# Graph layers with one attention layer: the two biases of the attention layer as one row added to the residual

## The chip, the cores and the metric

The kernel runs on one core of a Trainium2 chip. A core has TensorE (PE: matmuls, transposes; its results go to PSUM), VectorE (DVE), ScalarE (ACT) and GpSimd (POOL), each with its own instruction stream, and SyncE (SP), which issues the large DMAs. Streams meet only at semaphores. The metric is device time of one execution in microseconds.

## The reference, cut to what matters

32 graphs of 256 nodes with 384 features pass four layers; layers 0, 2 and 3 are graph attention layers (called GAT below), layer 1 is a six-head masked attention. Each layer ends in `x = layernorm(x + layer(x))`. Layer 1 computes

```python
q = _heads(seq_inputs @ Wq + bq)
k = _heads(seq_inputs @ Wk + bk)
v = _heads(seq_inputs @ Wv + bv)
scores = jnp.einsum('bhqd,bhkd->bhqk', q, k) / np.sqrt(HEAD_SIZE)
bias = jnp.where(graph_mask, 0.0, NEG)[:, None]
probs = jax.nn.softmax(scores + bias, axis=-1)
ctx = jnp.einsum('bhqk,bhkd->bhqd', probs, v)
return ctx @ Wf + bf
```

The rows of `probs` sum to one, so `bv` passes the softmax unchanged and the layer's result holds `bv @ Wf + bf` as a constant row.

## The kernel before, in words

A graph's 256 nodes lie in two tiles of 128 partitions (t = 0, 1), its 384 features in three chunks (k). A matmul in near-float32 precision is three f16 matmuls: high part by high part, high by low, low by high (`project_part`, L262 to L264). Graphs alternate between two sets of buffers, so the kernel has two kinds of steps in turn; a hardware loop (`pipeline`, L583) repeats a pair of them.

In the attention layer one step (`att_step`) handles three graphs at once: g, whose six heads are scored and summed; n, the next one, whose Q, K and V are projected; and b, the one before, whose result is projected by Wf and added to the residual. The order on each engine is written out by hand:

- TensorE (its `att_step`): project_q(n) in three parts between transposes of the probabilities of heads 0 and 1, transpose of b's attention result (`transpose_att`, instructions on L278), attend(g, 0), scores, project_k(n), and then the six parts of project_v(n) and of project_out(b) between transposes of the probabilities (L868), `attend` (L880) and `score_pair` (L857). Part t of V ends in a bias matmul (L256 into `ps_h`), and part t of the output in another (L256 into `ps_t`): the bias row in three f16 parts times a row of ones. That makes four bias matmuls a step.
- VectorE: for each head `max_scores` adds the mask (L1459) and writes the negated row maximum, 128 x 2 values, with a `tensor_scalar` on L1464 (`neg_max`). ScalarE needs it for the exponentials of that head (L1195), and TensorE transposes those. Near the step's end VectorE splits V (L1475) behind ScalarE's high part (L1188), finds the maxima of heads 0 and 1 of n, adds the residual (`add_residual`, L1499), takes the statistics (L286) and divides g's result into `att_flat` (L1487), which TensorE's next transpose waits for.
- GpSimd: `split_q(n)` (L1697, L1699), `split_k(n)` (L1708, L1710), `normalise(b)` (L304 to L312). `split_k` waits for VectorE's `keep_k` (L1448), `normalise` for the statistics.
- SyncE loads the residual of g (`load_res`, L544) when the residual of the graph two before has been read.

`gat_to_att` is the border step from layer 0 into layer 1, `prepare_rows` makes the bias rows of a layer on VectorE one layer ahead.

Of the kernel before, what the change touches and what calls it, by code (L numbers as in the profile page):

```python
# [28 lines left out]
P = 128  # L29
WSCALE = 64.0  # L30
# [74 lines left out]
def residual_graph_layers(nc, a, out):  # L105
    f32, f16, bf16, u8 = mybir.dt.float32, mybir.dt.float16, mybir.dt.bfloat16, mybir.dt.uint8
    ALU, ACT, AX = mybir.AluOpType, mybir.ActivationFunctionType, mybir.AxisListType
    B, N, C = a["x"].shape
# [20 lines left out]
    with ctx:  # L129
# [27 lines left out]
        row_hi = sb("row_hi", [4, C], f16)  # L157
        bias_row = sb("bias_row", [P, 2, C], f16)
        pick_row = sb("pick_row", [P, 2, P], f16)
        bias_col = sb("bias_col", [P, 2, KC])  # L160
        minus_half = sb("minus_half", [P, NT])
        w_scale_col = sb("w_scale_col", [P, NT, HEADS, 1])
# [276 lines left out]
        atthi_ready = Signal(sem("atthi_ready"), B, (ATT,))  # L439
        attlo_ready = Signal(sem("attlo_ready"), B, (ATT,))  # L440
        out_ready = Signal(sem("out_ready"), B, (ATT,), NT)

        def weights_of(name):
# [41 lines left out]
        def load_rows(sp, layer):  # L486
            if layer > 0:
                sp.wait_ge(rows_ready, layer)
            for i, r in enumerate(rows_of(layer)):
                for q in range(2):  # L490
                    row = 2 * i + q
                    sp.dma_start(row_in[row:row + 1, :].rearrange("o (h e) -> o h e", e=r.shape[-1]), r)\
                        .then_inc(small_loaded, 16)
            if layer == ATT:
                sp.dma_start(bias_col[:, 0, :], a[f"L{layer}_gnn_bq"]).then_inc(small_loaded, 16)
                sp.dma_start(bias_col[:, 1, :], a[f"L{layer}_gnn_bk"]).then_inc(small_loaded, 16)
            else:
                sp.dma_start(w_score[:, 0, :], a[f"L{layer}_gnn_wsrc"]).then_inc(small_loaded, 16)
                sp.dma_start(w_score[:, 1, :], a[f"L{layer}_gnn_wdst"]).then_inc(small_loaded, 16)

        def prepare_rows(dve, layer):
            def chain(ins):

                count["prep"] += 1
                ins.then_inc(prep_step, 1)
                dve.wait_ge(prep_step, count["prep"])

            dve.wait_ge(small_loaded, 16 * (N_CONSTANTS + (layer + 1) * N_ROWS))

            if layer != ATT:  # L510
                chain(nc.vector.tensor_scalar(row_in[:, :], row_in[:, :], row_pq[:, 4:5], None, ALU.add))
            chain(nc.vector.tensor_scalar(row_in[:, :], row_in[:, :], WSCALE, None, ALU.mult))
            chain(nc.vector.tensor_copy(row_hi[:, :], row_in[:, :]))
            chain(nc.vector.tensor_scalar(row_in[:, :], row_in[:, :], row_pq[:, 0:1], None, ALU.mult))
            chain(nc.vector.scalar_tensor_tensor(bias_row[0:4, layer % 2], row_hi[:, :], row_pq[:, 1:2],
                                                 row_in[:, :], op0=ALU.mult, op1=ALU.add))
            if layer == ATT:
                last = nc.vector.tensor_scalar(bias_col[:, 0, :], bias_col[:, 0, :], 1.0 / DH ** 0.5, None, ALU.mult)
            else:
                for i in range(2):  # L520
                    w = w_score[:, i, :].rearrange("p (k o) -> p k o", o=1).to_broadcast([P, KC, HEADS])
                    last = nc.vector.tensor_tensor(score_mat[:, layer % 2, :, i * HEADS:(i + 1) * HEADS],
                                                   head_of[:, :, :], w, ALU.mult)
            last.then_inc(rows_ready, 1)
# [65 lines left out]
        with nc.Block() as block:  # L590
# [48 lines left out]
            def _(pe):  # L639
# [198 lines left out]
                def project_v(g, t, k):  # L838
                    if t == 0 and k == 0:
                        pe.wait_ge(k_ready.sem, k_ready.at(g))  # L840
                    project_part(slot_of[ATT, WV], x_hi[:, g.p], x_lo[:, g.p], t, k, True)
                    if k == KC - 1:
                        last = add_bias(ps_h[:, t, 0:C], g.layer, 0)
                        if t == NT - 1:
                            last.then_inc(v_ps_ready.sem, 1)

                def score_pair(g, j):

# [42 lines left out]
                def project_out(g, t, k):  # L891
                    if t == 0 and k == 0:
                        pe.wait_ge(attlo_ready.sem, attlo_ready.at(g))
                    project_part(slot_of[ATT, WF], att_hi, att_lo, t, k, True, ps_t)
                    if k == KC - 1:
                        add_bias(ps_t[:, t, 0:C], g.layer, 1).then_inc(out_ready.sem, 1)

                def project_out_all(g):
                    for t in range(NT):
# [51 lines left out]
                def first(g):  # L951
# [16 lines left out]
                    values(g.next())  # L968
                    gat_step(g)

                def gat_to_att(g):

                    n, ahead = g.next(), g.next().next()
                    for i in range(HEADS):
                        if i == 0:
                            pe.wait_ge(w_lo_ready, splits_until(ATT, WF))
                            pe.wait_ge(rows_ready, ATT + 1)
                            pe.wait_ge(lo_ready.sem, lo_ready.at(n))
                            pe.wait_ge(gate_t_ready.sem, gate_t_ready.at(g))
                            project(slot_of[ATT, WV], x_hi[:, n.p], x_lo[:, n.p], n.layer, bias=0)\  # L980
                                .then_inc(v_ps_ready.sem, 1)
                        elif i == 4:
                            pe.wait_ge(w_lo_ready, splits_until(ATT, WK))
                            pe.wait_ge(v_ready.sem, v_ready.at(n))
                            project_T(n, slot_of[ATT, WQ], range(KC)).then_inc(q_ps_ready.sem, 1)
                        elif i == 8:
                            project_k(n, range(KC))
                        elif i == 10:
                            transpose_x(ahead)
                        if i + 2 < HEADS:  # L990
                            broadcast_scores(g, i + 2)
                        if i % HALF == 0:
                            start_half(g, i // HALF)
                        sum_head(g, i)
# [48 lines left out]
            def _(act):  # L1043
# [221 lines left out]
                def gat_to_att(g):  # L1265
# [7 lines left out]
                    act.wait_ge(gate_ps_ready.sem, gate_ps_ready.at(g))  # L1273
                    split_weights_hi(act, ATT, WQ)
                    split_weights_hi(act, ATT, WK)
                    keep_v_hi(n)
                    act.wait_ge(rows_ready, ATT + 1)
                    keep_q(n)
# [50 lines left out]
            def _(dve):  # L1329
# [164 lines left out]

                def add_residual(g):
                    dve.wait_ge(out_ready.sem, out_ready.at(g))
                    dve.wait_ge(res_loaded.of(g), res_loaded.at(g))
                    dve.wait_ge(normed.sem, normed.at(g.prev()))
                    nc.vector.scalar_tensor_tensor(y[:, :, :], ps_t[:, :, 0:C], 1.0 / WSCALE, x_res[:, g.p],  # L1499
                                                   op0=ALU.mult, op1=ALU.add).then_inc(y_ready.sem, 1)  # L1500
# [134 lines left out]
            def _(pool):  # L1635
# [66 lines left out]
                def split_k(g):  # L1702

                    pool.wait_ge(k_ready.sem, k_ready.at(g))
                    if is_gat(g.prev()):
# [4 lines left out]
                    nc.gpsimd.tensor_tensor(kT[g.p][:, 1], qk_raw[:, :, :], kT[g.p][:, 0], ALU.subtract)\  # L1710
                        .then_inc(k_split.sem, 1)

                def offloaded_weights(g, h):

                    pool.wait_ge(over_ready.sem, over_ready.at(g, OFFLOADED.index(h) + 1))
# [53 lines left out]
                def att_step(g):  # L1769
# [3 lines left out]
                        gat_back(b)  # L1773
                    split_q(n)
                    split_k(n)
                    normalise(b)

                def att_to_gat(g):
                    n, b = g.next(), g.prev()
                    scale_values(n)  # L1780
                    gate_values(n)
                    normalise(b)
                    keep_gvals_lo(n)
# [62 lines left out]
```

## Time and profile before

| | |
|---|---|
| three runs, us | 2419.47, 2419.49, 2424.51; median 2419.49 |
| profiled execution | 2419.69 us, of which the span of the trace is 2417.9 |
| busy over the span | PE 95%, DVE 87%, ACT 61%, POOL 57% |
| mean granted TensorE clock | 0.985 of full speed |

Times in rows are counted from the span's start. The attention layer lies between about 590 and 1330 us. A timeline row gives the start, the duration, the engine and line, what is written from what, and in brackets the idle time before it with what ended it. A duration of a matmul reaches from its first column to its modelled end; the distance from one start to the next is what the engine spends on it.

### The profile page before, as it was taken

Reading aid. Unit: us, or ns where it says so; the run is one execution under the profiler, and the core shown is the slowest. Engines: PE = TensorE matmul, PEld = TensorE weight load, DVE = VectorE, ACT = ScalarE, POOL = GpSimd, SP = SyncE. Lnnn points to the kernel's source line nnn. Section 1 sums busy time; section 2 is a strip of 40 time slices with the busy share of each in tenths; the row PEclk is TensorE's granted clock in tenths of the full one; section 3 lists DMA queues with packets and bytes.
Section 4 is the critical chain, followed back from the end, with each engine's and each line's share of the span. In section 5 each row is a group of like instructions: output and inputs, shape, how many; then the busy total and the mean of one; then the engine's idle time right before and its main releaser. Section 6 shows DMA issues by size and latency. Waiting matters only on the chain.

```text
span 2417.9 us, 73002 instructions
## 1 busy us (share of the span) xinstructions
PE 2302.0 (95%) x26624; PEld 1812.5 (75%) x26624; DVE 2114.3 (87%) x4620; ACT 1468.8 (61%) x2603; POOL 1374.4 (57%) x1329
## 2 busy tenths in 40 slices
PE   7899999996999999999997989999999999999995
PEld 5677877875777777777775767877877877887884
DVE  5999999997777778777876899999999999999997
ACT  4566666664666666666665556666666666666663
POOL 2677677675333333333332457777677677677676
PEclk9999999998999999999999999999999999999998
DMA  2322222222212112111211222222222222222221
GB/s 66 97 83 69 77 82 68 78 82 63 64 56 62 49 54 62 53 51 60 62 49 41 85 64 70 76 83 69 77 82 70 79 83 67 80 81 66 81 79 52
DMA packets 149890, 167.76 MB, mean 69 GB/s; under 512 B 45222, under 2 KB 149808, under 8 KB 149808
## 3 DMA queue, kind: packets, MB, share of 16 engines
q1 hardware_dynamic: 114992, 158.25, 21.2%
q10 hardware_dynamic: 34816, 8.40, 1.5%
q8 instruction: 53, 0.87, 0.1%
q14 instruction: 29, 0.24, 0.0%
HBM read 115.09 MB, written 50.33 MB: 68 GB/s over the span
## 4 chain that ended last, share of the span: by engine, by line
PE 61%; DVE 10%; issue 4%; ACT 1%; POOL 1%; DVEq 0%; ACTq 0%; POOLq 0%
PE ps_o L739 8%; PE ps_b L715 7%; PE ps_h L262 6%; PE ps_h L263 6%; PE ps_h L264 6%; PE ps_t L278 5%; PE ps_o L730 4%; PE ps_t L675 4%; PE ps_b L868 3%; PE ps_b L857 2%; PE ps_h L817 2%; PE ps_h L256 2%; PE ps_o L880 2%; DVE masked L1459 2%; DVE stats L286 1%
## 5 line engine op out<-in xcount | busy, mean ns | idle before, releaser
L1359 DVE SCALAR_TENSOR_TENSOR buf_a<-ps_b,mask 128x512 f16<-128x512 f32 x1152 | 765.7, 682 | 48.8 <-PE ps_b L715 40.9
L739 PEld LDWEIGHTS ps_o<-buf_b,buf_a 128*128 128x128 f16 x9216 | 414.1, 98 | 85.7 <-DVE buf_a L1359 3.8
L739 PE MATMUL ps_o<-buf_b,buf_a 128*128 128x66 f16 x9216 | 451.1, 193 | 3.3 <-DVE buf_a L1359 3.3
L262 PE MATMUL ps_h<-w_hi,x_hi 128*128 128x384 f16 x1338 | 437.8, 327 | 11.9 <-DVE x_lo L1332 9.1
L715 PE MATMUL ps_b<-s_parts,pick 128*128 128x256 f16 x2304 | 440.9, 273 | 4.0 <-DVE buf_a L1359 3.7
L264 PE MATMUL ps_h<-w_hi,x_lo 128*128 128x384 f16 x1338 | 437.8, 327 | 0.0
L263 PE MATMUL ps_h<-w_lo,x_hi 128*128 128x384 f16 x1338 | 437.6, 327 | 0.0
L1195 ACT ACTIVATE probs<-masked,neg_max 128x256 f32<-128x256 f32 x384 | 173.4, 501 | 159.5 <-DVE neg_max L1464 156.4
L715 PEld LDWEIGHTS ps_b<-s_parts,pick 128*128 128x128 f16 x2304 | 203.4, 98 | 79.4 <-DVE buf_a L1359 4.9
L1060 ACT ACTIVATE x_hi<-ps_t 128x768 f16<-128x768 f32 x128 | 103.8, 811 | 185.2 <-PE ps_t L278 183.4
L1688 POOL TENSOR_TENSOR buf_b<-buf_g,buf_b 128x792 f16<-128x792 f32 x96 | 157.4, 1640 | 96.1 <-ACT buf_b L1104 96.1
L304 POOL TENSOR_TENSOR var_eps<-mean_var,eps_whole 128x2 f32<-128x2 f32 x32 | 7.4, 231 | 334.2 <-DVE mean_var L298 334.2
L264 PEld LDWEIGHTS ps_h<-w_hi,x_lo 128*128 128x128 f16 x1338 | 131.2, 98 | 87.8 <-issue 1.7
L730 PE MATMUL ps_o<-buf_b,neg_adj 128*128 128x198 f16 x1536 | 171.7, 254 | 19.2 <-DVE buf_e L1376 19.1
L1665 POOL TENSOR_TENSOR y<-buf_d,x_res 128x768 f32<-128x768 f32 x96 | 180.5, 1880 | 14.8 <-POOL buf_d L1661 13.4
L1459 DVE CUSTOM_DVE_ANT_0 masked<-ps_b,neg_mask 128x256 f32<-128x256 f32 x384 | 146.8, 419 | 48.0 <-issue 47.1
L1469 DVE TENSOR_TENSOR probsT<-ps_b,probsT 128x512 f16<-128x512 f32 x192 | 126.3, 684 | 68.9 <-ACT probsT L1202 68.8
L320 ACT ACTIVATE x_out<-y,shift,rstd 128x384 f32<-128x384 f32 x256 | 165.1, 693 | 23.6 <-POOL shift L312 23.6
L1655 POOL TENSOR_TENSOR buf_d<-buf_d,x_plus 128x768 f32<-128x768 f32 x96 | 173.9, 1811 | 4.5 <-DVE buf_d L1394 4.5
L1661 POOL TENSOR_TENSOR buf_d<-buf_d,buf_c 128x768 f32<-128x768 f32 x96 | 174.5, 1818 | 0.6
L817 PE MATMUL ps_h<-x_hi,w_hi 128*128 128x256 f16 x576 | 159.0, 276 | 11.6 <-DVE v_sb L1475 11.6
L1064 ACT ACTIVATE th<-ps_h 128x768 f32<-128x768 f32 x96 | 77.8, 811 | 144.7 <-PE ps_h L264 144.7
(127 smaller groups left out, 5628.0 us busy)
## 6 DMA issues: line engine op xcount, KB each, us to landing
x_kept<-x_out SPq DMA_DIRECT2D x96, 384.0 KB, 2.7
x_in<-x_kept SPq DMA_DIRECT2D x96, 384.0 KB, 3.4
x_res<-x_kept SPq DMA_DIRECT2D x96, 384.0 KB, 3.2
x_in<-in_x SPq DMA_DIRECT2D x32, 384.0 KB, 3.5
x_res<-in_x SPq DMA_DIRECT2D x32, 384.0 KB, 3.2
out_x<-x_out SPq DMA_DIRECT2D x32, 384.0 KB, 2.5
mask<-in_adjT ACTq DMA_DIRECT2D x96, 64.0 KB, 2.0
pick<-s_parts SPq DMA_DIRECT2D x192, 6.0 KB
```

What stands on the lines that cost most here:

```text
L262: nc.tensor.matmul(dst, x_part, w_hi[:, w, k, :], start=(k == 0), stop=False)
L263: nc.tensor.matmul(dst, x_part, w_lo[:, w, k, :], start=False, stop=False)
L264: return nc.tensor.matmul(dst, x_rest, w_hi[:, w, k, :], start=False, stop=(k == KC - 1 and not more))
L715: last = nc.tensor.matmul(ps_b[:, h % 2, m * N:(m + 1) * N], pick[:, g.p, h, m * P:(m + 1) * P], s_parts[:, g.p, :], start=True, stop=True)
L730: nc.tensor.matmul(sums[:, t, :, 1, :], neg_adj[:, g.p, m, t * P:(t + 1) * P], vals[g.p][:, r, m, heads, EV:2 * EV], start=(m == 0 and r = ...
L739: last = nc.tensor.matmul(sums[:, t, h % HALF].rearrange("p r e -> p (r e)"), w_att[:, h % NW, m, t * P:(t + 1) * P], vals[g.p][:, r, m, h ...
L817: last = nc.tensor.matmul(qk_ps[:, e, :], w[:, slot, k, e * P:(e + 1) * P], x[:, g.p, k, :], start=(k == 0 and n == 0), stop=(k == KC - 1 ...
L1359: nc.vector.scalar_tensor_tensor(w_att[:, h % NW], ps_b[:, h % 2, :].rearrange("p (m n) -> p m n", m=NT), 0.0, mask[:, g.p], op0=ALU.is_lt ...
L1459: last = nc.vector.tensor_tensor_reduce(masked[:, h % 2, t, :], ps_b[:, h % 2, t * N:(t + 1) * N], neg_mask[g.p][:, t, :], 1.0, -3e38, ALU ...
L1655: nc.gpsimd.tensor_tensor(z_flat, z_exp, x_plus[:, :, :], ALU.subtract)\
L1661: nc.gpsimd.tensor_tensor(z_exp, z_flat, gate4[:, g.p], ALU.mult)\
L1665: nc.gpsimd.tensor_tensor(y[:, :, :], z_exp, x_res[:, g.p], ALU.add).then_inc(y_ready.sem, 1)
```

## The change

The bias matmuls of project_v and project_out are gone; their last ordinary matmul signals instead. Once, in the border step, TensorE computes `bv @ Wf + bf` (nine matmuls and one bias matmul into `ps_t`), ScalarE copies it to `att_bias`, and from then on GpSimd adds this row to the residual of each graph (`bias_residual`), after `split_k` and ahead of `normalise`. VectorE's `add_residual` waits for that instead of for the load. The fp16 parts of `bv` that this takes are loaded and prepared in layer 0. Allocations and semaphores are left out here.

```diff
@@ load_rows, prepare_rows (layer 1 only)
+                sp.dma_start(bv_col[:, :], a[f"L{layer}_gnn_bv"].rearrange("(k p) -> p k", p=P),
+                             allow_slow_non_contiguous=True).then_inc(small_loaded, 16)
...
+            if layer == ATT:
+                wide = bv_col[:, :].rearrange("p (k o) -> p k o", o=1).to_broadcast([P, KC, P])
+                chain(nc.vector.tensor_copy(bv_parts[:, 0], wide))
+                chain(nc.vector.tensor_tensor(bv_parts[:, 1], wide, bv_parts[:, 0], ALU.subtract))
@@ -838,11 +849,9 @@ project_v
-                    project_part(slot_of[ATT, WV], x_hi[:, g.p], x_lo[:, g.p], t, k, True)
-                    if k == KC - 1:
-                        last = add_bias(ps_h[:, t, 0:C], g.layer, 0)
-                        if t == NT - 1:
-                            last.then_inc(v_ps_ready.sem, 1)
+                    last = project_part(slot_of[ATT, WV], x_hi[:, g.p], x_lo[:, g.p], t, k, False)
+                    if k == KC - 1 and t == NT - 1:
+                        last.then_inc(v_ps_ready.sem, 1)
@@ -891,9 +900,9 @@ project_out
-                    project_part(slot_of[ATT, WF], att_hi, att_lo, t, k, True, ps_t)
+                    last = project_part(slot_of[ATT, WF], att_hi, att_lo, t, k, False, ps_t)
                     if k == KC - 1:
-                        add_bias(ps_t[:, t, 0:C], g.layer, 1).then_inc(out_ready.sem, 1)
+                        last.then_inc(out_ready.sem, 1)
@@ -968,6 +977,15 @@ TensorE, new
+                def project_bias():
+
+                    dst = ps_t[:, 0, 0:C]
+                    for k in range(KC):
+                        for part, w in ((0, w_hi), (0, w_lo), (1, w_hi)):
+                            nc.tensor.matmul(dst, bv_parts[:, part, k, :], w[:, slot_of[ATT, WF], k, :],
+                                             start=(k == 0 and part == 0 and w is w_hi), stop=False)
+                    add_bias(dst, ATT, 1).then_inc(bias_ps_ready, 1)
@@ -977,8 +995,9 @@ TensorE, gat_to_att
-                            project(slot_of[ATT, WV], x_hi[:, n.p], x_lo[:, n.p], n.layer, bias=0)\
+                            project(slot_of[ATT, WV], x_hi[:, n.p], x_lo[:, n.p], n.layer)\
                                 .then_inc(v_ps_ready.sem, 1)
+                            project_bias()
...
                         elif i == 10:
+                            pe.wait_ge(bias_kept, 1)
                             transpose_x(ahead)
@@ -1273,6 +1293,8 @@ ScalarE, gat_to_att
+                    act.wait_ge(bias_ps_ready, 1)
+                    nc.scalar.activation(att_bias[:, :], ps_t[:, 0, 0:C], ACT.Copy, scale=1.0 / WSCALE).then_inc(bias_kept, 1)
                     keep_v_hi(n)
@@ -1494,7 +1516,7 @@ VectorE, add_residual
-                    dve.wait_ge(res_loaded.of(g), res_loaded.at(g))
+                    dve.wait_ge(res_biased.sem, res_biased.at(g))
@@ -1710,6 +1732,14 @@ GpSimd
+                def bias_residual(g):
+
+                    if g.is_number(0):
+                        pool.wait_ge(bias_kept, 1)
+                    pool.wait_ge(res_loaded.of(g), res_loaded.at(g))
+                    row = att_bias[:, :].rearrange("p (o c) -> p o c", o=1).to_broadcast([P, NT, C])
+                    nc.gpsimd.tensor_tensor(x_res[:, g.p], x_res[:, g.p], row, ALU.add).then_inc(res_biased.sem, 1)
@@ -1773,10 +1803,12 @@ GpSimd, att_step and att_to_gat
                     split_k(n)
+                    bias_residual(g)
                     normalise(b)
 
                 def att_to_gat(g):
                     n, b = g.next(), g.prev()
+                    bias_residual(g)
                     scale_values(n)
```

GpSimd, first step of the loop's pair in the attention layer, before (registers and branches stand as ISA, REGISTER_ALU):

```order
L1697 TENSOR_TENSOR qT<-qk_raw,one 128x768
L1699 TENSOR_TENSOR qT<-qk_raw,qT 128x768
L1708 TENSOR_TENSOR kT<-qk_raw,one 128x768
L1710 TENSOR_TENSOR kT<-qk_raw,kT 128x768
L303 REGISTER_ALU
L304 TENSOR_TENSOR var_eps<-mean_var,eps_whole 128x2
```

The same place after the change; its lines are numbered some 22 higher:

```order
L1719 TENSOR_TENSOR qT<-qk_raw,one 128x768
L1721 TENSOR_TENSOR qT<-qk_raw,qT 128x768
L1730 TENSOR_TENSOR kT<-qk_raw,one 128x768
L1732 TENSOR_TENSOR kT<-qk_raw,kT 128x768
L1739 ISA
L1741 TENSOR_TENSOR x_res<-x_res,att_bias 128x768
L306 REGISTER_ALU
L307 TENSOR_TENSOR var_eps<-mean_var,eps_whole 128x2
```

One operation of 768 columns now stands directly behind the second half of `split_k`.

TensorE in the same loop, before, from the last probabilities' transpose to the scores of the next graph:

```order
L868 MATMUL ps_b<-ident,probs 128x128 x4
L262 MATMUL ps_t<-w_hi,att_parts 128x384
L263 MATMUL ps_t<-w_lo,att_parts 128x384
L264 MATMUL ps_t<-w_hi,att_parts 128x384
L256 MATMUL ps_t<-bias_row,pick_row 128x384
L262 MATMUL ps_h<-w_hi,x_hi 128x384
L263 MATMUL ps_h<-w_lo,x_hi 128x384
L264 MATMUL ps_h<-w_hi,x_lo 128x384
L256 MATMUL ps_h<-bias_row,pick_row 128x384
```

And after:

```order
L877 MATMUL ps_b<-ident,probs 128x128 x4
L265 MATMUL ps_t<-w_hi,att_parts 128x384
L266 MATMUL ps_t<-w_lo,att_parts 128x384
L267 MATMUL ps_t<-w_hi,att_parts 128x384
L265 MATMUL ps_h<-w_hi,x_hi 128x384
L266 MATMUL ps_h<-w_lo,x_hi 128x384
L267 MATMUL ps_h<-w_hi,x_lo 128x384
```

The two L256 are gone; the other two of a step go in the same way.

## Rows read from the trace of the kernel before

**Rows 1.** Stretch 660 to 1320, most of the attention layer: us, busy per engine, clock, DMA.
```profile
660.00:1320.00 660.00, 627.19 (x6858) 481.49 (x6856) 509.21 (x1625) 413.63 (x786) 216.49 (x231) 0.99 0.18 55
```

**Rows 2.** Chain that ended last, 903 to 935: start us, us, what.
```profile
907.31 0.97 DVE y L1499
...
908.30 1.02 DVE stats L286 x2
...
910.22 0.97 DVE att_flat L1487
...
911.30 0.87 PE ps_t L278 x6
```

**Rows 3.** Timeline of TensorE, one step: start us, us, line, tiles, [idle before].
```profile
920.89 0.33 PE L256 MATMUL ps_h<-bias_row,pick_row 128*128 128x384 f16 x1
...
923.80 0.60 PE L868 MATMUL ps_b<-ident,probs 128*128 128x128 f32 x4
...
924.73 0.33 PE L256 MATMUL ps_t<-bias_row,pick_row 128*128 128x384 f16 x1
...
925.38 0.33 PE L256 MATMUL ps_h<-bias_row,pick_row 128*128 128x384 f16 x1
...
928.23 0.33 PE L256 MATMUL ps_t<-bias_row,pick_row 128*128 128x384 f16 x1
...
933.08 0.87 PE L278 MATMUL ps_t<-ident,att_flat 128*128 128x128 f32 x6 [0.34 <-DVE att_flat L1487]
```

**Rows 4.** Timeline behind the V projection: ScalarE, VectorE.
```profile
925.74 0.81 ACT L1188 ACTIVATE v_sb<-ps_h 128x768 f16<-128x768 f32 x1 [0.70 <-PE ps_h L256]
...
926.58 0.96 DVE L1475 SCALAR_TENSOR_TENSOR v_sb<-ps_h,v_sb 128x768 f16<-128x768 f32 x1 [0.82 <-ACT v_sb L1188]
```

**Rows 5.** Timeline at 664 (GpSimd, VectorE); then one line of the groups.
```profile
664.69 1.64 POOL L1699 TENSOR_TENSOR qT<-qk_raw,qT 128x768 f16<-128x768 f32 x1
...
664.78 1.58 DVE L1464 TENSOR_SCALAR neg_max<-row_max 128x2 f32<-128x2 f32 x1
...
L1464 DVE TENSOR_SCALAR neg_max<-row_max 128x2 f32<-128x2 f32 x192 | 63.1, 329 | 6.7
```

**Rows 6.** Timeline of GpSimd and VectorE, same step.
```profile
919.65 1.64 POOL L1710 TENSOR_TENSOR kT<-qk_raw,kT 128x768 f16<-128x768 f32 x1
...
921.32 0.17 DVE L1464 TENSOR_SCALAR neg_max<-row_max 128x2 f32<-128x2 f32 x1
...
922.28 0.17 DVE L1464 TENSOR_SCALAR neg_max<-row_max 128x2 f32<-128x2 f32 x1
...
931.92 0.20 POOL L304 TENSOR_TENSOR var_eps<-mean_var,eps_whole 128x2 f32<-128x2 f32 x1 [10.63 <-DVE mean_var L298]
```

**Rows 7.** Groups by line: mean ns of GpSimd operations of 768 columns.
```profile
L1655 POOL TENSOR_TENSOR buf_d<-buf_d,x_plus 128x768 f32<-128x768 f32 x96 | 173.9, 1811 | 4.5 <-DVE buf_d L1394 4.5
...
L1697 POOL TENSOR_TENSOR qT<-qk_raw,one 128x768 f16<-128x768 f32 x32 | 47.0, 1468 | 38.6 <-ACT qk_raw L1181 38.6
```

**Rows 8.** Timeline of GpSimd, two operations in a row.
```profile
597.76 1.84 POOL L1665 TENSOR_TENSOR y<-buf_d,x_res 128x768 f32<-128x768 f32 x1
...
599.55 1.48 POOL L1697 TENSOR_TENSOR qT<-qk_raw,one 128x768 f16<-128x768 f32 x1
```

**Rows 9.** Timeline of the step after: VectorE, ScalarE, TensorE.
```profile
935.93 1.44 DVE L1464 TENSOR_SCALAR neg_max<-row_max 128x2 f32<-128x2 f32 x1
...
937.40 1.80 ACT L1195 ACTIVATE probs<-masked,neg_max 128x256 f32<-128x256 f32 x4 [0.81 <-DVE neg_max L1464]
...
938.36 0.65 PE L868 MATMUL ps_b<-ident,probs 128*128 128x128 f32 x4 [0.24 <-ACT probs L1195]
```

**Rows 10.** Timeline of SyncE: the load of the residual.
```profile
908.44 0.37 SPq L544 DMA_DIRECT2D x_res<-x_kept  x1
```

**Rows 11.** Timeline of VectorE at the border into the attention layer.
```profile
556.79 0.69 DVE L1359 SCALAR_TENSOR_TENSOR buf_a<-ps_b,mask 128x512 f16<-128x512 f32 x1 [1.70 <-PE ps_b L715]
```

**Rows 12.** Timeline of VectorE, preparing the bias rows.
```profile
104.69 0.35 DVE L513 CAST row_hi<-row_in 4x384 f16<-4x384 f32 x1
```

More of the change, by code:

```diff
@@ L159, in residual_graph_layers @@
         pick_row = sb("pick_row", [P, 2, P], f16)
+        bv_col = sb("bv_col", [P, KC])
+        bv_parts = sb("bv_parts", [P, 2, KC, P], f16)
+        att_bias = sb("att_bias", [P, C])
         bias_col = sb("bias_col", [P, 2, KC])
@@ L441, in residual_graph_layers @@
         out_ready = Signal(sem("out_ready"), B, (ATT,), NT)
+        res_biased = Signal(sem("res_biased"), B, (ATT,))
+        bias_ps_ready, bias_kept = sem("bias_ps_ready"), sem("bias_kept")
         def weights_of(name):
@@ L506, in chain @@
                 dve.wait_ge(prep_step, count["prep"])
-            dve.wait_ge(small_loaded, 16 * (N_CONSTANTS + (layer + 1) * N_ROWS))
-            if layer != ATT:
+            dve.wait_ge(small_loaded, 16 * (N_CONSTANTS + (layer + 1) * N_ROWS + (layer >= ATT)))
+            if layer == ATT:
+                wide = bv_col[:, :].rearrange("p (k o) -> p k o", o=1).to_broadcast([P, KC, P])
+                chain(nc.vector.tensor_copy(bv_parts[:, 0], wide))
+                chain(nc.vector.tensor_tensor(bv_parts[:, 1], wide, bv_parts[:, 0], ALU.subtract))
+            else:
                 chain(nc.vector.tensor_scalar(row_in[:, :], row_in[:, :], row_pq[:, 4:5], None, ALU.add))
```

## Prediction

> **What bounds the kernel now.** I read the windows by stage first, because the change touches one layer alone. Over the attention layer TensorE is busy 627 of 660 us, VectorE 509, GpSimd 216, and the granted clock is 0.99 [rows 1]. So TensorE sets the pace nearly everywhere, and GpSimd looks idle enough for one more operation. The chain of waits shows where TensorE does not set it: in each step the chain leaves TensorE, runs through VectorE's residual add, its statistics and the division into att_flat, and comes back at the transpose of att_flat at 911.30 [rows 2]. The next such transpose, at 933.08, again waited for att_flat [rows 3]. I call this start T. A step thus has two stretches: from T to the last V matmul, paced by TensorE, and from there to the next T, paced by ScalarE's and VectorE's split of V and what stands behind it [rows 4].
>
> **What is removed.** The starts of the two bias matmuls at 924.73 and 925.38 lie 0.65 us apart with four matmuls of one size to that distance [rows 3], so one costs 0.163 us of TensorE. A step has four [rows 3]: V tile 0 (920.89), output tile 0 (924.73), V tile 1 (925.38), output tile 1 (928.23). The first three lie ahead of the end of V, from which VectorE's stretch starts, and would give 3 x 0.163 = 0.49 us a step. The fourth lies in VectorE's stretch: TensorE only reaches T earlier and waits 0.163 us longer for att_flat. So even with nothing against it the change takes 0.49 us off a step, not 0.65.
>
> **What is added in each step.** GpSimd gets one addition of 768 f32 columns behind split_k. The trace has no such operation with a row repeated over the tiles; the nearest rows are the plain f32 subtraction in place at 1.81 us and, with an operand of stride zero inside, 1.47 us [rows 7]. I take 1.81, since here the inner 384 columns are all read, and keep 1.47 for the range; above, I allow 2.1 for the row that is not there. As time of GpSimd it is hidden: normalise, queued behind it, sat idle 10.63 us before its statistics came [rows 6], and split_q of the next step stands behind that. Its own wait, the load of x_res, was issued at 908.44 [rows 10], more than 12 us before. The added wait of add_residual, with the statistics and the division queued behind it on VectorE, costs nothing either: the row was added one step earlier.
>
> What is not hidden is what a running GpSimd operation does to VectorE's neg_max. At 664.78 neg_max of 128 x 2 values began 0.09 us behind the start of GpSimd's operation (664.69 + 1.64 = 666.33) and took 1.58 us, to 666.36; where nothing ran beside it, it took 0.17 [rows 5, 6]. Over 192 of them the mean is 329 ns [rows 5], which is 192 x 0.16 = 31 us of such holding before the change, one neg_max in nearly every step, under split_q. So this VectorE instruction is held until the GpSimd operation ends. The Trainium skill (SBUF — State Buffer, section Who interferes with whom) says so as a rule: VectorE and GpSimd share one pair of ports, an instruction that takes it keeps it to its end, the other is blocked entirely, and `tensor_scalar` is among those that can ask for both ports. The trace agrees, with the 1.58 us. By that rule the change makes the layer slower; without it, faster.
>
> Where does the new operation meet neg_max? split_k's second half ends at 919.65 + 1.64 = 921.29, and neg_max of head 4 starts at 921.32, that of head 5 at 922.28 [rows 6]: now both just miss it. GpSimd starts an operation whose waits are met about 0.05 us before the recorded end of the one ahead: 599.55 against 597.76 + 1.84 = 599.60 [rows 8]. So the new one starts at 921.24, some 0.08 us ahead of neg_max of head 4, and holds it to 921.24 + 1.81 + 0.02 = 923.07 in place of 921.49.
>
> From there I follow the chain with the one step where head 2 was held: neg_max ended at 935.93 + 1.44 = 937.37, and the transpose of its probabilities started at 938.36, 0.99 us later; four exponentials took 1.80 us, 0.94 for a head with the gap [rows 9]. Head 4's transpose cannot start before 923.07 + 0.99 = 924.06. Head 5's neg_max needs some 0.89 us of VectorE behind head 4's (923.96), but ScalarE is busy with head 4 to 923.10 + 0.94 = 924.04, then with head 5 to 924.98; its transpose starts at about 925.01. It started at 923.80 [rows 3]. That is 1.21 us late. The V bias of tile 0 was ahead of it and vanishes in this wait. Behind it two removed matmuls still count (output tile 0, V tile 1): minus 0.33. And TensorE's longer wait at T lets split_q, and all that hangs on it, run about 0.08 us earlier against T: half of the 0.163 above, the other half being spent on waiting for the last probabilities. The end of V, and with it T, moves by 1.21 - 0.33 - 0.08 = +0.80 us a step.
>
> **What is added once.** At the border TensorE gets ten matmuls less two bias matmuls, 8 x 0.163 = 1.30 us, ahead of a broadcast that VectorE waited 1.70 us for [rows 11]: I count all of it. ScalarE's copy and its wait there lie beside two weight splits of VectorE, which keep_v_lo follows anyway; the wait of TensorE ahead of transpose_x comes long after that copy. In layer 0 VectorE prepares two f16 parts of bv, 384 columns each; the cast of 384 columns took 0.35 us, with its gap 0.38 [rows 12], so 0.8 us, on an engine that TensorE waits for there. The extra small DMA is loaded two steps ahead: nothing. The first and the last attention steps have another order; I count them at nothing, between minus 0.65 us (four bias matmuls) and plus 1.6 (one held neg_max each).
>
> **Sum.** Both parts of a full step, V of the next graph and the output of the last, stand in 30 steps (graphs 1 to 30): 30 x 0.80 = 24.0; with 1.3 and 0.8 that is +26.1 us. On the profiled execution's 2419.69 us this gives 2445.8, say 2446; the median of the runs, 2419.49, differs by 0.2 us only.
>
> **Rivals.**
> - The ports don't matter here: neg_max runs beside the new operation, for example because that reads too little at a time to keep VectorE out. Then 30 x 0.49 = 14.7 us are won, 2.1 spent once: 2407. For it: TensorE is the busiest engine, and in most steps five of six neg_max run undisturbed. Against it: the hold at 664.78, by an operation of the same kind, to that operation's end. Chance 0.11.
> - VectorE wins the race for head 4, and only head 5 is held. The margin of 0.08 us is smaller than the one seen, 0.09 [rows 5]. Then the new operation runs from about 921.49 to 923.30, neg_max of head 5 ends at 923.32, and its transpose starts at 923.32 + 0.03 + 0.94 + 0.07 = 924.36, 0.56 late: 0.56 - 0.33 - 0.08 = +0.15 a step, 30 x 0.15 + 2.1 = 6.6 us: 2426. It decides wherever neg_max reaches the port first; if it does in every second step, the time is halfway, 2436. Chance 0.18 for the two.
> - The hold is longer than I count, because the new operation takes more than 2.1 us or a late head 5 drags the scores of the next graph as well: each 0.3 us is 9 us, so 2455 and more. Chance 0.05.
> - The change does what it says without this meeting, or costs and gains cancel: 2415 to 2424. Nothing in the rows points there. Chance 0.04.
>
> **Numbers.** The forecast, neg_max of head 4 held in nearly every step, has the rest, 0.62. With 1.47 us in place of 1.81 a step costs 0.46 and the time is 2436; with 2.1 us it is 1.09 and 2455. The range 2424 to 2456 holds the forecast and most of the second rival. What a measurement of this kernel can tell from no change is 0.2%, 4.8 us: faster 0.11, within 0.05, slower 0.84.
>
> **What would show it.** In the changed profile: no L256 rows from the attention steps; the added row's operation at 1.5 to 2 us directly behind split_k; neg_max with two held instructions a step in place of one, its mean rising from 329 ns to near 590 (192 x 0.17 plus 31 steps of 1.6 us more); TensorE waiting about 1.3 us for probabilities at the transpose of head 4; a longer step, by 0.8 us, with a busy share of TensorE below 627 in 660. I am wrong if neg_max of heads 4 and 5 stays at 0.17 us while the new operation runs, or if TensorE's wait there does not appear; and wrong in size if the operation takes other than 1.8 us or the held one is head 5 alone.

## The result: 1.1% slower, and the profile after

The changed kernel takes 2448.61 us (median of five runs, 2447.14 to 2450.58) against 2419.49 before (five runs, 2419.46 to 2424.51): ratio 1.0112, 95% interval 1.0101 to 1.0124. The forecast was 2446. Its profiled execution has a span of 2445.3 us, 27.4 more than before.

Windows of the changed kernel over the stretch of [rows 1] (length, busy per engine in the order PE, PE loads, VectorE, ScalarE, GpSimd, then clock, DMA share, GB/s):

```profile
660.00:1320.00 660.00, 601.88 (x6629) 457.83 (x6629) 541.82 (x1599) 400.67 (x769) 262.59 (x254) 1.00 0.18 54
```

TensorE is busy 25 us less in this window than in [rows 1], which means that it stood idle for 58.1 us in place of 32.8. VectorE gained 33, though the change gave it nothing to do in this layer. The groups by line say where (busy us, mean ns | idle before, releaser):

```profile
L1215 ACT ACTIVATE probs<-masked,neg_max 128x256 f32<-128x256 f32 x384 | 172.7, 501 | 202.8 <-DVE neg_max L1486 202.3
L877 PE MATMUL ps_b<-ident,probs 128*128 128x128 f32 x768 | 119.9, 279 | 43.0 <-ACT probs L1215 41.5
...
L1486 DVE TENSOR_SCALAR neg_max<-row_max 128x2 f32<-128x2 f32 x192 | 109.7, 571 | 6.7
...
L1741 POOL TENSOR_TENSOR x_res<-x_res,att_bias 128x768 f32<-128x768 f32 x32 | 57.8, 1807 | 0.0
```

neg_max (L1486, before L1464) went from a mean of 329 ns [rows 5] to 571, 46.6 us in all. TensorE now waits 43.0 us ahead of the transposes of the probabilities; the same group of before, from its answer by line:

```profile
L868 PE MATMUL ps_b<-ident,probs 128*128 128x128 f32 x768 | 118.3, 277 | 8.2 <-ACT probs L1195 8.0
```

One step in the timeline of the changed kernel (start, duration, engine, line):

```profile
906.15 1.65 POOL L1721 TENSOR_TENSOR qT<-qk_raw,qT 128x768 f16<-128x768 f32 x1
...
906.51 1.31 DVE L1486 TENSOR_SCALAR neg_max<-row_max 128x2 f32<-128x2 f32 x1
...
912.37 1.65 POOL L1732 TENSOR_TENSOR kT<-qk_raw,kT 128x768 f16<-128x768 f32 x1
913.98 1.81 POOL L1741 TENSOR_TENSOR x_res<-x_res,att_bias 128x768 f32<-128x768 f32 x1
...
914.04 1.76 DVE L1486 TENSOR_SCALAR neg_max<-row_max 128x2 f32<-128x2 f32 x1
...
915.84 1.80 ACT L1215 ACTIVATE probs<-masked,neg_max 128x256 f32<-128x256 f32 x4 [3.97 <-DVE neg_max L1486]
...
916.53 0.17 DVE L1486 TENSOR_SCALAR neg_max<-row_max 128x2 f32<-128x2 f32 x1
...
916.80 0.66 PE L877 MATMUL ps_b<-ident,probs 128*128 128x128 f32 x4 [1.19 <-ACT probs L1215]
```

Read it from top to bottom. The addition begins at 913.98, 0.04 us ahead of the recorded end of split_k (912.37 + 1.65 = 914.02). neg_max of head 4 comes 0.06 us later and ends at 915.80, 0.01 to 0.03 behind the addition (913.98 + 1.81 = 915.79). ScalarE starts its exponentials then, and TensorE, which had nothing else to do, waits 1.19 us. neg_max of head 5, at 916.53, is free again. This meeting is there 31 times, with a mean of 1.73 us for neg_max; in each, neg_max ends 23 to 27 ns behind the addition.

The step, from T to T over 20 steps, first before the change, then after:

```profile
754.76 0.87 PE L278 MATMUL ps_t<-ident,att_flat 128*128 128x128 f32 x6 [0.34 <-DVE att_flat L1487]
...
1200.56 0.87 PE L278 MATMUL ps_t<-ident,att_flat 128*128 128x128 f32 x6 [0.34 <-DVE att_flat L1487]
```

```profile
765.24 0.87 PE L281 MATMUL ps_t<-ident,att_flat 128*128 128x128 f32 x6 [0.45 <-DVE att_flat L1509]
...
1226.65 0.87 PE L281 MATMUL ps_t<-ident,att_flat 128*128 128x128 f32 x6 [0.46 <-DVE att_flat L1509]
```

445.80 / 20 = 22.29 us became 461.41 / 20 = 23.07: +0.78 a step.

Where the 27.4 us of the two profiled executions arose is seen by laying the same instruction of both side by side: ScalarE's split of a graph's x, the first behind each stage, with its start before, after, and the shift.

| up to | before | after | shift | gained in the stage |
|---|---|---|---|---|
| the first loads of layer 0 | 7.31 | 8.73 | +1.42 | +1.4 |
| ahead of preparing layer 1 | 92.55 | 94.05 | +1.51 | +0.1 |
| layer 1's weights and rows prepared | 118.72 | 122.38 | +3.66 | +2.15 |
| through the border step | 585.03 | 590.04 | +5.00 | +1.3 |
| through the attention layer | 1328.80 | 1357.40 | +28.61 | +23.6 |
| layer 3's weights prepared | 1420.82 | 1448.09 | +27.27 | -1.3 |
| last graph | 2361.72 | 2389.01 | +27.29 | 0.0 |

### The profile page after: what moved, and what is told of

Its sections match the earlier page's. It is cut to its first block, busy times and chain, and to the rows that moved or that the text cites. A ratio compares the mean times of both kernels' runs of the same rounds, so it can differ in the third digit from the quotient of the medians.

```text
span 2445.3 us, 72817 instructions
## 1 busy us (share of the span) xinstructions
PE 2290.5 (94%) x26506; PEld 1797.3 (73%) x26506; DVE 2160.1 (88%) x4622; ACT 1462.3 (60%) x2604; POOL 1431.4 (59%) x1361
## 4 chain that ended last, share of the span: by engine, by line
PE 48%; DVE 16%; issue 9%; ACT 1%; POOL 1%; DVEq 0%; ACTq 0%; POOLq 0%
PE ps_o L750 7%; PE ps_b L726 7%; PE ps_h L265 5%; PE ps_h L267 5%; PE ps_h L266 5%; PE ps_o L741 4%; PE ps_t L686 4%; PE ps_t L281 4%; DVE probsT L1491 3%; DVE masked L1481 3%; DVE neg_max L1486 2%; PE ps_h L259 2%; DVE qk_raw L1470 2%; PE ps_b L877 2%; DVE stats L289 1%
## 5 line engine op out<-in xcount | busy, mean ns | idle before, releaser
L323 ACT ACTIVATE x_out<-y,shift,rstd 128x384 f32<-128x384 f32 x256 | 165.2, 693 | 23.6 <-POOL shift L315 23.6
```

## The experiments

Theory: the addition costs time only because neg_max, a VectorE instruction of 0.17 us, is held to the addition's end. Rivals: GpSimd's operation costs the same wherever it runs; or the removal of the matmuls itself disturbs TensorE. All twelve kernels and their steps (T of the ninth step, T twenty steps later, a twentieth of the difference) stand in the table at the end of this section. The kernel before was timed beside them each time; its medians were 2420.87, 2421.58 and 2423.22, so ratios are the safer comparison.

**The addition later (e1_later).** GpSimd waits for neg_max of head 5, which opens some 5 us without a neg_max.

```diff
                     pool.wait_ge(res_loaded.of(g), res_loaded.at(g))
+                    pool.wait_ge(max_ready.sem, max_ready.at(g, MH))
```

> Everything of the change stays; GpSimd's addition of the bias row additionally waits until VectorE has written neg_max of head 5, so that it runs in the stretch of some 5 us in which no neg_max is issued. Theory (the cost is neg_max of head 4 held by the running addition): the hold of 1.75 us goes, neg_max of heads 4 and 5 take 0.17 us, TensorE's wait ahead of head 4's transposes goes, and the step gets 0.49 us shorter than before the change (three of four removed bias matmuls): 2419.5 - 30 x 0.49 + what is spent once (1.3 at the border, 1 to 4 us in layer 0) = 2407 to 2411. Rival 1, any GpSimd operation of this length costs VectorE or ScalarE the same wherever it runs: stays near 2448. Rival 2, the removal of the bias matmuls itself disturbs the order on TensorE: above 2425.

2404.87 us, ratio 0.9930 (0.9916 to 0.9944): 44 us below the changed kernel by starting one operation 1.3 us later (1.21 behind the start of neg_max of head 4, in place of 0.06 ahead of it). Its timeline, GpSimd and VectorE:

```profile
919.44 0.17 DVE L1486 TENSOR_SCALAR neg_max<-row_max 128x2 f32<-128x2 f32 x1
920.40 0.17 DVE L1486 TENSOR_SCALAR neg_max<-row_max 128x2 f32<-128x2 f32 x1
...
920.65 1.82 POOL L1742 TENSOR_TENSOR x_res<-x_res,att_bias 128x768 f32<-128x768 f32 x1 [1.25 <-DVE neg_max L1486]
```

Heads 4 and 5 take 0.17 us again, and the addition starts behind both. Both rivals fall. The time is 2 us under the range expected, because the step fell by 0.63 us and not 0.49 (below).

**Another form of neg_max (e2_reduce).** The addition stays where the change put it.

```diff
-                    nc.vector.tensor_scalar(neg_max[:, h % 2, :], row_max[:, h % 2, :], -1.0, None, ALU.mult)\
-                        .then_inc(max_ready.sem, 1)
+                    nc.vector.tensor_reduce(neg_max[:, h % 2, :], row_max[:, h % 2, :].rearrange("p (t o) -> p t o", o=1),
+                                            AX.X, ALU.max, negate=True).then_inc(max_ready.sem, 1)
```

> The addition stays where the change put it, directly behind split_k; VectorE writes neg_max by another instruction, a negated maximum over one element (tensor_reduce, same 128 x 2 values), in place of the tensor_scalar. Theory (it is the form of this instruction, one that may take both port pairs, which is held): no neg_max is held any more, all 192 near 0.2 us, those under split_q too, and the time is at or below that of the late addition: 2400 to 2410. Rival 1, any VectorE instruction that reads and writes SBUF is held while GpSimd works: mean of neg_max stays near 570 ns, time near 2448. Rival 2, the hold goes but the new form costs more by itself (0.1 us on six heads, in part on the path): 2410 to 2425.

2401.99 us, ratio 0.9919 (0.9906 to 0.9932). Its timeline, then the group:

```profile
913.06 1.82 POOL L1741 TENSOR_TENSOR x_res<-x_res,att_bias 128x768 f32<-128x768 f32 x1
...
913.41 0.15 DVE L1486 TENSOR_REDUCE neg_max<-row_max 128x2 f32<-128x2 f32 x1
914.37 0.15 DVE L1486 TENSOR_REDUCE neg_max<-row_max 128x2 f32<-128x2 f32 x1
```

```profile
L1486 DVE TENSOR_REDUCE neg_max<-row_max 128x2 f32<-128x2 f32 x192 | 29.7, 155 | 6.7
```

The addition runs from 913.06 to 914.88, two neg_max begin and end inside it, and none of 192 is held. GpSimd works as long as before; so it is not its work that costs, but the held instruction. Where the step of the late addition was 21.66 us, this one's is 21.41: the holds under split_q, which the kernel before had too, are gone as well.

**No addition (e3_no_add).** GpSimd's operation is left out, and with it the two biases; VectorE waits for the load as before.

```diff
-                    dve.wait_ge(res_biased.sem, res_biased.at(g))
+                    dve.wait_ge(res_loaded.of(g), res_loaded.at(g))
...
                     split_k(n)
-                    bias_residual(g)
                     normalise(b)
...
```

> GpSimd's addition is left out, and with it the two biases of the attention layer; the rest of the change stays (no bias matmuls, the row computed once at the border). Theory: the four removed matmuls give 0.49 us a step, 14.7 us in all, less 3 to 5 us spent once: 2408 to 2411, with a step of 21.80 us on average. If all four removed matmuls count (0.65 a step): 2403 to 2406. If a removed matmul gives nothing because TensorE is not what bounds the step: 2423. neg_max as before the change: mean 330 ns.

2402.99 us, ratio 0.9934 (0.9919 to 0.9948), step 21.67 us, the same as with the late addition: there the addition is free. Taking the four matmuls out is worth 22.29 - 21.67 = 0.62 us a step, nearly their full 0.65, where the forecast had 0.49.

**The addition alone (e4_add_only).** The bias matmuls of the attention steps are put back, so that the biases are added twice; of the edit, the part in project_out:

```diff
...
-                    last = project_part(slot_of[ATT, WF], att_hi, att_lo, t, k, False, ps_t)
+                    project_part(slot_of[ATT, WF], att_hi, att_lo, t, k, True, ps_t)
                     if k == KC - 1:
-                        last.then_inc(out_ready.sem, 1)
+                        add_bias(ps_t[:, t, 0:C], g.layer, 1).then_inc(out_ready.sem, 1)
```

> The addition on GpSimd stays and the bias matmuls of the attention steps are put back as before, so that the biases are added twice. Theory: the hold of head 4 moves the transposes of head 5 by 1.21 us; the removed matmuls had given back 0.33 us behind them, the 0.16 ahead of them vanishes in the wait, 0.08 came by an earlier split_q; so with the matmuls back a step costs 1.21 us more than before, 23.50 us on average: 2419.5 + 36 + 4 = 2460. Rival, matmuls and hold simply add (0.77 measured for the whole change plus 4 x 0.163): 1.42 a step, 2466. Rival, removal gave nothing: near 2448.

2464.49 us, ratio 1.0176 (1.0163 to 1.0189), step 23.54 us: +1.25 where 1.21 was expected, and 1.42 by plain adding. In the timeline of TensorE:

```profile
899.28 0.66 PE L879 MATMUL ps_b<-ident,probs 128*128 128x128 f32 x4 [1.03 <-ACT probs L1217]
```

The wait is 0.16 us shorter than the 1.19 of the changed kernel: the length of one bias matmul, which vanishes in the wait as the forecast had it. So of 0.65 us of removed matmuls 23.54 - 23.07 = 0.47 came through beside the hold. The time lies 4 us above the 2460 expected: 30 x 0.04 of it is the step, and 2.7 came in the last step of the layer with the border to layer 2, which took 56.92 us by the marks of the table above, against 54.25 in the changed kernel, at a mean granted clock of 0.91 against 0.94.

**Half the addition (e5_half).** The first tile alone.

```diff
-                    nc.gpsimd.tensor_tensor(x_res[:, g.p], x_res[:, g.p], row, ALU.add).then_inc(res_biased.sem, 1)
+                    nc.gpsimd.tensor_tensor(x_res[:, g.p, 0:1], x_res[:, g.p, 0:1], row[:, 0:1], ALU.add).then_inc(res_biased.sem, 1)
```

> GpSimd's addition, at the place where the change put it, covers the first tile of nodes alone (384 columns in place of 768), so that nodes 128 to 255 of each graph lack the two biases of the attention layer. Theory (head 4 is held to the end of the addition, so its lateness follows the length of the operation): the addition takes 0.9 us, neg_max of head 4 some 0.85 us in place of 1.73, the step gets 0.87 us shorter than with the full addition: 23.07 - 0.87 = 22.20 us, 2448.6 - 26 = 2422. Rival, the mere presence of an operation at that place costs: 2448. Rival, a hold below the slack of TensorE costs nothing: 2405.

2425.14 us, ratio 1.0012 (1.0003 to 1.0021), step 22.27. Timeline of GpSimd and VectorE:

```profile
925.45 1.00 POOL L1741 TENSOR_TENSOR x_res<-x_res,att_bias 128x384 f32<-128x384 f32 x1
...
925.51 0.95 DVE L1486 TENSOR_SCALAR neg_max<-row_max 128x2 f32<-128x2 f32 x1
```

The hold follows the length of the operation: 0.81 us less of addition gave 0.81 us less of hold and 0.80 us less of step (23.07 to 22.27). That is what a wait on the path looks like, with no slack in between. The time lies 3 us above the 2422 expected; 2.9 of them arose outside the attention layer, in the first graph of layer 2 (17.40 us by the same marks against 14.54 in the changed kernel, granted clock 0.80 against 1.00).

**The addition behind normalise (e6_after_norm).** The order alone is changed.

```diff
                     split_k(n)
-                    bias_residual(g)
                     normalise(b)
+                    bias_residual(g)
```

> The addition is written behind normalise(b), ahead of the next step's split_q, with no other wait. Theory: neg_max of head 4 is free again (0.17 us). The addition starts near 904.0 in the step's time and moves split_q by 1.2 us, so neg_max of head 2 is held to the end of split_q's first half, in one parity by 0.8 us in place of 1.3, and neg_max of head 3 by some 0.9 us to the end of the second half, 0.25 us later than it ends now: 21.66 to 21.95 us a step, 2404 to 2413. Rival, the cost of the addition is the same wherever it runs: 2448. Rival, the later split of Q delays the K that waits for it: above 2420.

2417.40 us, ratio 0.9986 (0.9977 to 0.9995). Timeline of GpSimd and VectorE:

```profile
913.87 1.81 POOL L1741 TENSOR_TENSOR x_res<-x_res,att_bias 128x768 f32<-128x768 f32 x1
915.63 1.47 POOL L1719 TENSOR_TENSOR qT<-qk_raw,one 128x768 f16<-128x768 f32 x1
...
916.87 0.26 DVE L1486 TENSOR_SCALAR neg_max<-row_max 128x2 f32<-128x2 f32 x1
...
917.18 1.64 POOL L1721 TENSOR_TENSOR qT<-qk_raw,qT 128x768 f16<-128x768 f32 x1
...
917.85 1.00 DVE L1486 TENSOR_SCALAR neg_max<-row_max 128x2 f32<-128x2 f32 x1
```

Head 4 is free and split_q is pushed back. Now head 3 is held by its second half (1.00 us on average, in 29 steps), and head 2 by its first half in every second step (0.72 us on average, 17 times; in the others, as here, 0.24 to 0.27). The step, 21.88, lies in the range expected, the time 4 us above it. By the same marks this kernel had already lost 5.7 us at the second attention step, 2.3 of them in the first: there neg_max of head 5 met the addition, 1.69 us, which I had not looked for. TensorE was busy for 1.14 of the 3 us from 612, and over the next 3 us its granted clock was 0.59; in the same place of the kernel before it was 1.00.

**Two tensors in (e8_tensor_tensor).**

```diff
-                    nc.vector.tensor_scalar(neg_max[:, h % 2, :], row_max[:, h % 2, :], -1.0, None, ALU.mult)\
+                    nc.vector.tensor_tensor(neg_max[:, h % 2, :], row_max[:, h % 2, :], minus_one[:, :], ALU.mult)\
```

> As the change, but VectorE writes neg_max as a product of two tensors in SBUF (row_max times a column pair of -1) in place of tensor_scalar. Theory A (every VectorE instruction with two inputs in SBUF is held by a GpSimd operation that reads SBUF): held as before, mean of neg_max near 570 ns, time near 2448. Theory B (only the tensor_scalar form, which may take both ports for one input, is held): no hold, 0.17 to 0.2 us each, 2400 to 2405 as with the negated maximum.

2449.55 us, ratio 1.0119 (1.0104 to 1.0135), step 23.06: the changed kernel's. Its timeline and its group:

```profile
934.18 1.81 POOL L1741 TENSOR_TENSOR x_res<-x_res,att_bias 128x768 f32<-128x768 f32 x1
...
934.26 1.75 DVE L1486 TENSOR_TENSOR neg_max<-row_max,minus_one 128x2 f32<-128x2 f32 x1
```

```profile
L1486 DVE TENSOR_TENSOR neg_max<-row_max,minus_one 128x2 f32<-128x2 f32 x192 | 109.0, 568 | 6.7
```

A product of two tensors in SBUF is held just as long (mean 1.72 us, 31 times), as this expectation's theory A has it; it is not tensor_scalar alone. That it hinges on GpSimd's reading of SBUF was not tested: no run has a GpSimd operation in that place that only writes.

**The kernel before, with the free form (e9_before_reduce).** The edit of e2_reduce in the kernel before.

> The kernel before the change, bias matmuls and all, with neg_max as a negated maximum (tensor_reduce) that GpSimd does not hold. Theory: the 30 holds of head 2 or 3 under split_q (1.2 us each) were on the path of TensorE in part; with the change their removal gave 21.66 - 21.41 = 0.24 us a step, so 7 us here: 2419.5 - 7 = 2412. Rival, with the bias matmuls in place TensorE hides it: 2419. Rival, it gives as much as all of the waits for probabilities: 2405.

2410.23 us, ratio 0.9956 (0.9943 to 0.9970), step 21.97. The groups of neg_max and of the transposes that wait for it:

```profile
L868 PE MATMUL ps_b<-ident,probs 128*128 128x128 f32 x768 | 116.9, 275 | 4.3 <-ACT probs L1195 4.2
...
L1464 DVE TENSOR_REDUCE neg_max<-row_max 128x2 f32<-128x2 f32 x192 | 29.8, 155 | 6.7
```

So the kernel before was itself losing 0.32 us a step to the same hold, under split_q, somewhat more than the 0.24 expected.

**One column at a time (e10_columns), and both cures (e7_later_reduce).** First two tensor_scalar of 128 x 1; then e1_later and e2_reduce together. The edit of e10_columns:

```diff
-                    nc.vector.tensor_scalar(neg_max[:, h % 2, :], row_max[:, h % 2, :], -1.0, None, ALU.mult)\
-                        .then_inc(max_ready.sem, 1)
+                    for t in range(NT):
+                        last = nc.vector.tensor_scalar(neg_max[:, h % 2, t:t + 1], row_max[:, h % 2, t:t + 1], -1.0, None, ALU.mult)
+                    last.then_inc(max_ready.sem, 1)
```

> As the change, but neg_max is written by two tensor_scalar instructions of one column (128 x 1) in place of one of 128 x 2. Theory A (the form holds whatever its size): the first of head 4 is held 1.7 us as before, the second runs free, time 2449 to 2453. 
> Both cures at once: the addition waits for neg_max of head 5, and neg_max is the negated maximum that nothing holds. Theory (the addition cost time through the held neg_max alone): no gain over the negated maximum by itself, 21.41 us a step, 2400 to 2403. Rival, the addition also costs something by its place besides the hold: below 2398.

e10_columns: 2396.76 us, ratio 0.9893 (0.9878 to 0.9908), the lowest median of all, from four runs, and 5 us below the range expected. e7_later_reduce: 2401.29, ratio 0.9909 (0.9895 to 0.9922). The timeline of e10_columns, and its group:

```profile
914.48 1.81 POOL L1742 TENSOR_TENSOR x_res<-x_res,att_bias 128x768 f32<-128x768 f32 x1
...
914.83 0.21 DVE L1487 TENSOR_SCALAR neg_max<-row_max 128x1 f32<-128x1 f32 x2
915.80 0.21 DVE L1487 TENSOR_SCALAR neg_max<-row_max 128x1 f32<-128x1 f32 x2
```

```profile
L1487 DVE TENSOR_SCALAR neg_max<-row_max 128x1 f32<-128x1 f32 x384 | 41.3, 149 | 6.7
```

The same operation, two columns in one instruction, was held 1.76 us; one column each, the pair takes 0.21 us in the middle of the addition, as this expectation's theory B has it. The runs show that this shape is free; the reason that theory B gives, nothing to split over two ports, they do not show. With the free form the place of the addition no longer matters (21.41 us a step in both). The three best kernels have the same step within 0.02 us and their intervals overlap, so which of them is fastest is open. Where the 5 us by which e10_columns lies below its range come from is open too; its step is not it.

| kernel | T, ninth step | T, 20 steps on | step | median us |
|---|---|---|---|---|
| before | 799.35 | 1245.14 | 22.29 | 2419.49 |
| the change | 811.37 | 1272.79 | 23.07 | 2448.61 |
| e1_later | 800.74 | 1233.91 | 21.66 | 2404.87 |
| e2_reduce | 796.17 | 1224.43 | 21.41 | 2401.99 |
| e3_no_add | 795.81 | 1229.14 | 21.67 | 2402.99 |
| e4_add_only | 815.34 | 1286.18 | 23.54 | 2464.49 |
| e5_half | 803.77 | 1249.11 | 22.27 | 2425.14 |
| e6_after_norm | 804.17 | 1241.71 | 21.88 | 2417.40 |
| e7_later_reduce | 795.46 | 1223.58 | 21.41 | 2401.29 |
| e8_tensor_tensor | 808.53 | 1269.82 | 23.06 | 2449.55 |
| e9_before_reduce | 795.29 | 1234.62 | 21.97 | 2410.23 |
| e10_columns | 797.53 | 1226.10 | 21.43 | 2396.76 |

## Why the prediction was right, step by step

- **The meeting.** Forecast: the addition starts 0.08 us ahead of neg_max of head 4, in nearly every step. Measured: 0.07 to 0.08 us in 29 of 31 steps, 0.78 and 0.35 in two early ones. All 31 were held. The order of 0.08 us rested on two rows, [rows 6, 8], and the rival in which VectorE wins never came up.
- **The length.** Forecast 1.81 us by [rows 7]; mean 1.807. A row repeated over the tiles costs no more than a plain operand.
- **The chain behind it.** Forecast: TensorE waits about 1.3 us, head 5 comes 1.21 us late. Measured 1.19, and +1.25 a step where the hold stands alone.
- **What the matmuls give back beside it.** Forecast 0.33 + 0.08 = 0.41, measured 0.47. The 0.08 was to come from a split_q that runs earlier, half of 0.163 by argument. The holds under split_q are in fact 0.13 us shorter on average, 1.27 in e4_add_only and 1.14 in the changed kernel, which would make 0.46; that each of these 0.13 us reaches the step is not shown. The sum, +0.80, met 0.78.
- **What the matmuls are worth without it.** This term was too small: 0.49 against 0.62. With every hold gone (e9_before_reduce to e2_reduce) it is 21.966 - 21.413 = 0.55. So some 0.07 of it goes with the holds under split_q, which are 1.20 us on average before and 1.12 in e3_no_add: the 0.08 that the forecast counted in the one sum and forgot in the other. The last 0.06 is open. It did not touch the forecast, but the rival without a hold would have ended lower than its 2407.
- **Once, at the border.** Forecast 1.30, measured 1.33. That it fits so closely is luck of this execution: by the marks of the table above this stage cost 1.26 to 1.33 us in four of the ten kernels that have the change's border step and 2.3 to 2.4 in the other six, at a lower granted clock (means of the sixth eighth of the stage: 0.58 in the four, 0.50 in the six).
- **Once, in layer 0.** This term was mis-sized: 0.8 against 2.15. Its two parts, on the changed kernel's VectorE:

```profile
105.87 0.54 DVE L519 CAST bv_parts<-bv_col 128x384 f16<-128x384 f32 x1
106.44 0.56 DVE L520 TENSOR_TENSOR bv_parts<-bv_col,bv_parts 128x384 f16<-128x384 f32 x1
107.03 0.35 DVE L523 TENSOR_SCALAR row_in<-row_in 4x384 f32<-4x384 f32 x1
```

From 105.87 to 107.03 they take 1.16 us; the row that I priced them by [rows 12] had 4 partitions and no repeated operand. This stage took 26.2 us in the two kernels without the change's preparation (before and e9_before_reduce), 27.3 to 27.5 in six of the ten with it, and 28.2 to 28.3 in the changed kernel and the other three. So the added work costs some 1.2 us. The other 1 us of the changed kernel is TensorE's clock: the means of the sixth eighth of this stage are 0.69 to 0.71 in the six and 0.50 in the four. The six are those in which the border cost more. Together the two stages cost 3.3 to 3.7 us in all ten, where 2.1 was forecast; why one gives what the other takes is open. Windows of before, this stage and that of layer 3's weights, where TensorE takes up work again, then the same two of after:

```profile
108.00:112.00 4.00, 4.00 (x44) 3.58 (x42) 2.46 (x6) 0.81 (x1) 0.00 (x0) 0.69 0.44 162
...
1408.00:1414.00 6.00, 5.62 (x41) 4.69 (x42) 3.75 (x7) 0.81 (x1) 0.00 (x0) 0.50 0.00 0
```

```profile
110.50:114.50 4.00, 4.00 (x30) 3.56 (x29) 1.89 (x4) 0.37 (x1) 0.00 (x0) 0.50 0.20 73
...
1436.60:1442.60 6.00, 5.59 (x52) 5.01 (x53) 4.35 (x8) 1.85 (x3) 0.00 (x0) 0.73 0.01 3
```

In the first place the granted clock stood at its lower level (0.50, which is 1.2 of 2.4 GHz) for all of the 4 us after the change, and at a mean of 0.69 before it. In the second it is the other way round, 0.50 before and 0.73 after, and that gave the 1.3 us back. Ahead of each, TensorE had stood nearly still: busy 0.38 of 5 us and 0.15 of 6 in the first, not at all for 6 us in the second. The change adds no work to the stage of layer 3, which took 26.5 to 28.0 us in the twelve kernels.
- **The first 1.4 us** are a weight that landed later. Among the kernels with the same code there this mark moved by 0.0 (e3_no_add, e8_tensor_tensor) to 1.95 us (e1_later), so it is scatter.

By terms then: 23.6 in the attention layer where 24.0 was forecast, 1.3 where 1.3 was, and 2.3 where 0.8 was (1.5 + 2.15 - 1.3, with what is scatter and clock): 27.3 against 26.1. That the whole comes so close is in part luck: the load that landed later, the layer-0 term that was too small and the clock in layer 3 cancel to 1.5 us. What was right by its mechanism, and was tested apart, is the 23.6. The medians differ by 29.1, 1.7 us more than these two executions, which lies within the 3.4 us over which the runs of the changed kernel spread.

## What to carry to other kernels

Before GpSimd is given "free" work, look at which small VectorE instructions with both ends in SBUF fall into it: a tiny one that ScalarE and TensorE wait for is held to the end of the GpSimd operation, and its length no longer counts. In the trace such a hold shows as a few long instances of an instruction that otherwise takes 0.17 us, all of them ending 15 to 30 ns behind a GpSimd operation. It is cured by a wait that moves the addition (2404.87), or, better, by another form of the small instruction (2396.76 to 2401.99), which also cures the holds that the tuned kernel had all along.

## What the runs showed of the hardware

- Which form is held, in one place and beside the same addition: tensor_scalar of 128 x 2 (1.73 us mean) and tensor_tensor of 128 x 2 with two inputs in SBUF (1.72); not tensor_reduce of 128 x 2 (0.155) and not tensor_scalar of 128 x 1 (0.15). The Trainium skill (SBUF — State Buffer, section Who interferes with whom) has three of these: `tensor_scalar` may take the shared ports, two SBUF inputs contend with a GpSimd instruction that reads SBUF, `tensor_reduce` does not contend on this chip. The traces agree, with these numbers. The free 128 x 1 form I had not expected to be so clean: 31 of 31 pairs of head 4 ran inside the addition at 0.15 us each.
- Two more VectorE instructions ran beside the addition at their usual length, both with one input in PSUM: the masked maxima (0.42 us in 63 such cases of e2_reduce, 0.42 over all) and the split of the probabilities (0.69 us in 31 cases of e1_later, 0.68 over all).
- Not every GpSimd operation holds to its recorded end: in the kernel before, neg_max at 608.13 began inside an operation on 128 x 2 values (rstd, 607.76 to 608.46) and took 0.17 us; so did the one at 614.94 of the changed kernel (614.42 to 615.15). So "held to the end of the GpSimd operation" has an exception here; what sets it apart is open.
- Behind a weight preparation, in which TensorE stands still, the granted clock came back at different moments in different executions. One such place moved the time by 0.9 to 1.4 us either way.
